# Weight quantization cut into 512-column steps and issued inside the V and U loops of a fused two-layer kernel on eight cores

## The chip, the cores and the metric

The program runs on all 8 cores of one Trainium2 chip, each core on its own eighth of the tokens: for each of 2 sequences, 8 blocks of 130 positions (128 of its own and one more on each side), together 2080 columns. The cores share the inputs and exchange nothing. The metric is the device time in microseconds of the slowest core.

## The reference

The reference is a network of two layers. What matters for the change is the last block, whose two weight matrices are made ternary with one scale each, and the attention-like block ahead of it:

```python
def _L1_attn_ref(x, Wu, bu, Wv, bv, Wo, bo, zero, pos):
    xn = _simple_rmsnorm(x)
    u = jax.nn.silu(jnp.einsum('nbe,de->nbd', xn, Wu) + bu)
    v = jax.nn.silu(jnp.einsum('nbe,de->nbd', xn, Wv) + bv)
    # v is mixed over two neighbouring rows by a causal Toeplitz product: oh
    o = u * o
    out = jnp.einsum('nbd,ed->nbe', o, Wo) + bo + shortcut

def _L1_ffn_ref(x, w1, conv_w, conv_b, w2):
    def weight_quant(w):
        scale = 1.0 / jnp.clip(jnp.mean(jnp.abs(w)), 1e-05)
        return jnp.clip(jnp.round(w * scale), -1, 1) / scale
    # activations are quantized too, then
    # h = xq @ wq1.T, depthwise conv, silu, quantize, h @ wq2.T

x = _layernorm(x + _L0_attn_ref(...))
x = _layernorm(x + _L0_ffn_ref(...))
x = _layernorm(x + _L1_attn_ref(...))
x = _layernorm(x + _L1_ffn_ref(...))
```

w1 and w2 are fp32 matrices of 4096 x 1024 and 1024 x 4096. Each must be read in full for its mean before one element can be quantized.

## The kernel before

The kernel keeps the activations of its columns on chip as X (fp32) and XB (bf16), 128 partitions x 8 channel chunks x 2080 columns, and works in column tiles of `ST` = 416, so `NT` = 5 tiles. Instructions are not emitted at once: every helper of class `K` appends to a list per engine (SP as "sync", PE as "tensor", DVE as "vector", ACT as "scalar", POOL as "gpsimd"), and each engine runs its own list in order. `k.wait(eng, sem, v)` appends a wait to one list. So where a line of Python stands decides what it is queued behind on its engine.

`build_fused` emits, one after the other: phase 1 (attention), phase 2 (the LoRA feed-forward of layer 0, ending in the norm `emit_postln` tagged pl2), the weight quantization, phase 3 (the u/v block), phase 4 (the quantized feed-forward). `_phase_gate` makes all engines wait for a phase's last semaphore.

The quantization is `emit_wquant`, called for w1T (1024 x 4096, 8 chunks of 128 rows x 4096 columns) and then w2T (4096 x 1024, 32 chunks of 128 x 1024). It has a first pass (SP loads a chunk into one of two buffers `wqs`, DVE reduces |w| into a column of `wqp`), a middle piece (PE, DVE and ACT turn the sums into the scale and spread it to all partitions, `wqw`), and a second pass. A chunk of the second pass goes through five operations, each waiting for the one before: SP loads it again; DVE scales it and adds a magic constant (`wqc`); POOL subtracts the constant (`wqi`), which rounds; DVE clamps to -1 and 1; DVE multiplies by the scale (`wqo`, bf16); SP stores it to a buffer in device memory (`w1qd`, `w2qd`) that phase 4 reads. On SP's list the store of a chunk stands ahead of the load of the next one:

```python
        vd = k.dma(q, wstr[b][:], src_h[:, ch, :], f"wq{q}e{b}")
        ...
        k.wait(q, "p4q4", v4)
        k.dma(q, wq_dram[:, ch * width:(ch + 1) * width], wqo[b][:], f"wq{q}o{b}")
```

At the end all five engines wait for the last quantized chunk.

Phase 3 (`emit_phase3`) first makes the RMS statistics of all columns. Then the V loop runs over 2 halves of Wv, each loaded by POOL into `w3w`, and 5 tiles; the U loop does the same for Wu. One pass over a tile is `emit_xn(t)` and 8 output chunks. `emit_xn` has PE broadcast the row of factors, ACT copy it (`a3sb`), and POOL write the eight parts of the normed tile into the one buffer `xn`, which is the front of XB; it waits for all matmuls issued so far (`p3mm`), and PE waits for all eight parts (`p3xnw`). For each output chunk PE then does 8 matmuls into one of two PSUM tiles (`p3psv`), ACT applies silu (`p3u`), and DVE writes or multiplies `g_all`. Behind the U loop POOL loads Wo (`w3o`), and the output loop of 5 x 8 chunks of 16 matmuls adds to X; a norm (pl3) ends the phase.

The lines that the trace names are those of the helpers: L116 a DMA, L120 a matmul, L127 and L128 copies, L132 an activation, L136 `tensor_tensor`, L140 `tensor_scalar`, L144 `scalar_tensor_tensor`, L148 a reduction.

Of the kernel before, what the change touches and what calls it, by code (L numbers as in the profile page):

```python
# [16 lines left out]
DCH = 8  # L17
# [12 lines left out]
DH = 4096  # L30
# [257 lines left out]
def Xc(k, ch, a, b, step=1):  # L288
    return k.t["X"][:, ch * NCOL + a: ch * NCOL + b: step] if step != 1 else \
        k.t["X"][:, ch * NCOL + a: ch * NCOL + b]  # L290
# [416 lines left out]
def io_names(io):  # L707
    return {kk: ap.tensor.name for kk, ap in io.items() if hasattr(ap, "tensor")}
# [308 lines left out]
def emit_phase3(k, io):  # L1017
    X, XB = k.t["X"], k.t["XB"]
    ones1 = k.t["ones1_f"]
# [22 lines left out]
    k.wait("vector", ssem, sval)  # L1042
    k.cp("vector", arow3[0:1, :], ar[0:1, :], inc="p3ar")
    k.wait("tensor", "p3ar", k.val("p3ar"))
    for s in ("ns_qs", "ns_tm", "ns_rb", "ns_rbe", "p3ar"):
        k.wait("gpsimd", s, k.val(s))
    k.pop_scope()

    ps_a = k.ps("p3psa", [128, ST], F32)
    ps_v = [k.ps(f"p3psv{j}", [128, ST], F32) for j in range(2)]  # L1050

    onesb = k.t["ones1_b"]

# [16 lines left out]
    for half in range(2):  # L1070
        k.wait("gpsimd", "p3mx", k.val("p3mx"))
        k.wait("gpsimd", "p3mm", k.val("p3mm"))
        vw = k.dma("gpsimd", ww[:].rearrange("p (c w) -> p c w", c=DCH),
                   io["WvT"].rearrange("(c p) w -> p c w", p=128)[:, :, half * 1024:(half + 1) * 1024],
                   f"p3w{half}")
        k.wait("tensor", f"p3w{half}", vw)
        for t in range(NT):
            a = t * ST
            emit_xn(t)
            for oc in range(8):  # L1080
                pv = ps_v[oc % 2]
                occ = half * 8 + oc
                k.wait("tensor", f"p3ve{oc % 2}", k.val(f"p3ve{oc % 2}"))
                for ch in range(DCH):
                    k.mm(pv[:], ww[:, ch * 1024 + oc * 128: ch * 1024 + (oc + 1) * 128],
                         xn[:, ch * ST:(ch + 1) * ST], start=(ch == 0), stop=(ch == DCH - 1),
                         inc=("p3mm" if ch == DCH - 1 else None))
                k.wait("scalar", "p3mm", k.val("p3mm"))
                k.wait("scalar", f"p3mx{oc % 2}", k.val(f"p3mx{oc % 2}"))
                vsl = k.act(k.t["p3u"][:, (oc % 2) * ST:(oc % 2 + 1) * ST], pv[:], AF.Silu,  # L1090
                            bias=bv[:, occ:occ + 1], inc=f"p3ve{oc % 2}")
                vch = k.t["p3u"][:, (oc % 2) * ST:(oc % 2 + 1) * ST]
                gch = g_all[:, occ * NCOL + a: occ * NCOL + a + ST]
                k.wait("vector", f"p3ve{oc % 2}", vsl)
                vA = k.tsc("vector", gch, vch, ze[:, occ:occ + 1], None, ALU.mult,
                           inc=f"p3mx{oc % 2}")
                k.wait("vector", f"p3mx{oc % 2}", vA)
                k.stt("vector",
                      g_all[:, occ * NCOL + a + 1: occ * NCOL + a + ST: 2],
                      vch[:, 0:ST - 1:2], pe[:, occ:occ + 1],  # L1100
                      g_all[:, occ * NCOL + a + 1: occ * NCOL + a + ST: 2],
                      ALU.mult, ALU.add, inc=f"p3mx{oc % 2}")
    for half in range(2):
        k.wait("gpsimd", "p3mx0", k.val("p3mx0"))
        k.wait("gpsimd", "p3mx1", k.val("p3mx1"))
        k.wait("gpsimd", "p3mm", k.val("p3mm"))
        vw = k.dma("gpsimd", ww[:].rearrange("p (c w) -> p c w", c=DCH),
                   io["WuT"].rearrange("(c p) w -> p c w", p=128)[:, :, half * 1024:(half + 1) * 1024],
                   f"p3wu{half}")
        k.wait("tensor", f"p3wu{half}", vw)  # L1110
        for t in range(NT):
            a = t * ST
            emit_xn(t)
            for oc in range(8):
                pv = ps_v[oc % 2]
                occ = half * 8 + oc
                k.wait("tensor", f"p3ve{oc % 2}", k.val(f"p3ve{oc % 2}"))
                for ch in range(DCH):
                    k.mm(pv[:], ww[:, ch * 1024 + oc * 128: ch * 1024 + (oc + 1) * 128],
                         xn[:, ch * ST:(ch + 1) * ST], start=(ch == 0), stop=(ch == DCH - 1),  # L1120
                         inc=("p3mm" if ch == DCH - 1 else None))
                k.wait("scalar", "p3mm", k.val("p3mm"))
                k.wait("scalar", f"p3mx{oc % 2}", k.val(f"p3mx{oc % 2}"))
                vsl = k.act(k.t["p3u"][:, (oc % 2) * ST:(oc % 2 + 1) * ST], pv[:], AF.Silu,
                            bias=bu[:, occ:occ + 1], inc=f"p3ve{oc % 2}")
                uch = k.t["p3u"][:, (oc % 2) * ST:(oc % 2 + 1) * ST]
                gch = g_all[:, occ * NCOL + a: occ * NCOL + a + ST]
                k.wait("vector", f"p3ve{oc % 2}", vsl)
                k.tt("vector", gch, gch, uch, ALU.mult, inc=f"p3mx{oc % 2}")
    k.wait("tensor", "p3mm", k.val("p3mm"))  # L1130
    k.pop_scope()
    k.wait("gpsimd", "p3mx0", k.val("p3mx0"))
    k.wait("gpsimd", "p3mx1", k.val("p3mx1"))
    k.wait("gpsimd", "p3mm", k.val("p3mm"))
# [6 lines left out]
    for t in range(NT):  # L1141
        a = t * ST
        for oc in range(DCH):
            s = oc % 2
            pv = ps_v[s]
            tsb = k.t["p3u"][:, s * ST:(s + 1) * ST]
            k.wait("tensor", f"p3oe{s}", k.val(f"p3oe{s}"))
            for kc in range(16):
                k.mm(pv[:], wo[:, kc * 1024 + oc * 128: kc * 1024 + (oc + 1) * 128],
                     g_all[:, kc * NCOL + a: kc * NCOL + a + ST],  # L1150
                     start=(kc == 0), stop=(kc == 15),
                     inc=("p3om" if kc == 15 else None))
            k.wait("vector", "p3om", k.val("p3om"))
            k.wait("vector", f"p3xo{s}", k.val(f"p3xo{s}"))
            vt = k.stt("vector", tsb, pv[:], bo[:, oc:oc + 1], Xc(k, oc, a, a + ST),
                       ALU.add, ALU.add, inc=f"p3oe{s}")
            k.wait("gpsimd", f"p3oe{s}", vt)
            k.tt("gpsimd", Xc(k, oc, a, a + ST), tsb, Xc(k, oc, a, a + ST), ALU.add,
                 inc=f"p3xo{s}")
    for s in ("p3xo0", "p3xo1"):  # L1160
        k.wait("tensor", s, k.val(s))
        k.wait("scalar", s, k.val(s))
# [603 lines left out]
    return io  # L1766


def _phase_gate(k, sem, val):
    for eng in K.ENGINES:  # L1770
        k.wait(eng, sem, val)


def build_fused():
    stack = ExitStack()
    nc = bass.Bass("TRN2", target_bir_lowering=False)
    io = declare_io_fused(nc)
    with stack:
        k = K(nc, stack)
        alloc_common(k, io, stream=False)  # L1780
        k.push_scope()
        k.t["X"] = k.sb("X", [128, DCH * NCOL], F32)
        k.t["XB"] = k.sb("XB", [128, DCH * NCOL], BF16)
        emit_load_stream(k, io)
        s1, v1 = emit_phase1(k, io)
        _phase_gate(k, s1, v1)
        k.release_sems(("p1", "ldx"))
        k.dma("sync", io["xspill"], k.t["X"][:], "fsp1")
        k.wait("sync", "fsp1", k.val("fsp1"))
        io["x1ref"] = io["xspill"]  # L1790
        s2, v2 = emit_phase2(k, io)
        for s in ("p2ra0", "p2ra1", "pl_nc", "pl_nm", "pl_na", "pl_abe", "ns_qs",
                  "ns_rbe", "ns_rb", "ns_tm", "ns_rows"):
            k.wait("sync", s, k.val(s))
            k.wait("vector", s, k.val(s))
            k.wait("gpsimd", s, k.val(s))
        emit_wquant(k, io, "w1T", io["w1qd"], DCH, DH, q="sync")
        emit_wquant(k, io, "w2T", io["w2qd"], 32, 1024, q="sync")
        io["wquant_done"] = True
        _phase_gate(k, s2, v2)  # L1800
        k.release_sems(("p2", "dq_", "fsp1"))
        s3, v3 = emit_phase3(k, io)
        _phase_gate(k, s3, v3)
        k.release_sems(("p3",))
        k.dma("sync", io["xspill"], k.t["X"][:], "fsp2")
        k.wait("sync", "fsp2", k.val("fsp2"))
        _phase_gate(k, "fsp2", k.val("fsp2"))
        k.pop_scope()
        io["xstate"] = io["xspill"]
        s4, v4 = emit_phase4(k, io)  # L1810
        k.wait("sync", s4, v4)
        k.finalize()
    return nc, io_names(io)
# [31 lines left out]
```

How the kernel before makes its waits and increments, by code:

```python
    def _post(self, eng, fn, inc, inck):  # L93
        if inc is None:
            self.ops[eng].append(fn)
            return None
        s = self._sem(inc)
        s[1] += inck
        h = s[0]
        self.ops[eng].append(lambda e, fn=fn, h=h, k=inck: fn(e).then_inc(h, k))
        return s[1]
# [1 line left out]
    def wait(self, eng, sem, v):  # L103
        if not v:
            return
        h = self._sem(sem)[0]
        assert v <= self._sem(sem)[1], f"wait beyond emitted incs: {sem} {v}"
        self.ops[eng].append(lambda e, h=h, v=v: e.wait_ge(h, v))
# [50 lines left out]
    def barrier(self, tag):  # L159
        s = self._sem("bar_" + tag)
        h = s[0]
        s[1] += len(self.ENGINES)
        tgt = s[1]
        for eng in self.ENGINES:
            self.ops[eng].append(lambda e, h=h: e.nop().then_inc(h, 1))
        for eng in self.ENGINES:
            self.ops[eng].append(lambda e, h=h, t=tgt: e.wait_ge(h, t))
```

## Time and profile before

| | us |
|---|---|
| median of 2 runs | 6141.24 |
| lowest, highest | 6129.27, 6153.2 |
| the profiled execution: its time | 6129.13 |
| its span on the slowest core (core 5) | 6127.6 |
| spans of the eight cores | 6082.7 to 6127.6 |

The trace is that of core 5. Positions are microseconds from the start of the span. An engine's busy time counts its computing instructions, not its waits and not the issue of DMAs. A row of a timeline shows start, duration, engine, line and operation, and in brackets how long the engine had been idle and what released it. The granted clock is that of TensorE, as a share of full speed.

### The profile page before, as it was taken

What the parts mean: (1) busy time and instruction counts of PE and PEld (TensorE: products, weight loads), DVE (VectorE), ACT (ScalarE), POOL (GpSimd) and SP (SyncE); (2) the same over time, 40 slices, a digit from 0 to 9 for tenths busy, and PEclk for the clock granted to TensorE, in tenths of its full rate; (3) what the DMA queues carried; (4) which work ended last, traced back from release to release, by engine and by line L of the source; (5) the groups of instructions that cost most, each with busy time, mean ns of one, the idle gap of its engine ahead of it and who ended that gap; (6) DMA issues with size and microseconds to landing.
All of it is one profiled execution on the core that took longest, in us unless ns stands there. A gap on an engine that the chain in (4) does not pass through costs nothing.

```text
span 6127.6 us, 38287 instructions; the slowest of 8 cores (6082.7 to 6127.6 us)
## 1 busy us (share of the span) xinstructions
PE 2255.3 (37%) x11808; PEld 1177.0 (19%) x11808; DVE 1899.7 (31%) x2905; ACT 856.0 (14%) x1551; POOL 1426.7 (23%) x944
## 2 busy tenths in 40 slices
PE   1345431662652653000015557513332423324243
PEld 0111110221221221000002223212222322223132
DVE  0013341332332334523213211423323333233332
ACT  0000031332332222100012220300000000000000
POOL 0000040110110113320213332413333333332433
PEclk9665555776776776555557778756666656566566
DMA  9840007004003001434220001040000000000000
GB/s 151 110 62 0 0 25 153 1 0 110 1 1 103 1 0 56 144 123 151 87 57 14 14 14 28 1 173 0 14 14 0 14 0 14 14 0 14 0 14 7
DMA packets 129334, 258.78 MB, mean 42 GB/s; under 512 B 16457, under 2 KB 79058, under 8 KB 124242
## 3 DMA queue, kind: packets, MB, share of 16 engines
q1 hardware_dynamic: 78802, 202.24, 10.6%
q0 software_dynamic: 50336, 54.11, 6.7%
q8 instruction: 102, 1.67, 0.1%
q14 instruction: 94, 0.77, 0.0%
HBM read 268.22 MB, written 42.21 MB: 51 GB/s over the span
## 4 chain that ended last, share of the span: by engine, by line
PE 34%; DVE 19%; DMA 18%; POOL 15%; issue 7%; ACT 5%; SPq 1%; DVEq 0%; ACTq 0%; another core or an unknown queue 0%; POOLq 0%
PE p4pm L120 8%; PE psm L120 8%; PE p3psv L120 6%; POOL p4tB L136 5%; DMA xkv<-xT 4%; POOL p4tA L136 4%; DMA wqsw2T<-w2T 3%; POOL XB L136 3%; DVE p4tA L136 2%; DMA wqsw1T<-w1T 2%; DVE Y L136 2%; DVE X L136 2%; DVE p4cmt L148 2%; DMA qbuf<-qTw 2%; DMA sbuf<-sTe 2%
## 5 line engine op out<-in xcount | busy, mean ns | idle before, releaser
L136 POOL TENSOR_TENSOR Y<-Y,p2asb 128x416 f32<-128x416 f32 x120 | 144.4, 1236 | 1238.5 <-ACT p2bsb L127 1238.5
L120 PE MATMUL p4pm<-p4xq,w1q 128*128 128x260 bf16 x2048 | 262.3, 295 | 400.0 <-DVE p4h L136 316.8
L136 POOL TENSOR_TENSOR p4tB<-p4h,cw 128x2048 f32<-128x2048 bf16 x64 | 297.2, 4644 | 409.8 <-DVE p4h L136 278.1
L120 PE MATMUL p3psv<-XB,w3w 128*128 128x416 bf16 x1280 | 276.5, 386 | 190.7 <-POOL XB L136 190.7
L120 PE MATMUL p4pm<-p4c,w2q 128*128 128x256 bf16 x2048 | 241.8, 284 | 229.6 <-DVE p4c L140 229.6
L120 PEld LDWEIGHTS p4pm<-p4xq,w1q 128*128 128x128 bf16 x2048 | 209.5, 104 | 456.4 <-issue 407.9
L120 PEld LDWEIGHTS p4pm<-p4c,w2q 128*128 128x128 bf16 x2048 | 207.5, 102 | 267.4 <-issue 235.1
L136 POOL TENSOR_TENSOR XB<-X,a3sb 128x416 bf16<-128x416 f32 x160 | 164.5, 1061 | 303.4 <-ACT a3sb L127 303.4
L120 PE MATMUL psm<-VB,w2b 128*128 128x416 bf16 x960 | 214.5, 372 | 14.5 <-ACT t1s L127 14.5
L136 DVE TENSOR_TENSOR p4tA<-p4tA,p4tB 128x2048 f32<-128x2048 f32 x64 | 146.7, 2292 | 234.9 <-POOL p4tB L136 234.8
L123 PE MATMUL p4pt<-idenb,p4c 128*128 128x128 bf16 x512 | 64.7, 306 | 417.2 <-ACT p4c L132 334.1
L120 PEld LDWEIGHTS p3psv<-XB,w3w 128*128 128x128 bf16 x1280 | 137.4, 108 | 327.3 <-issue 252.2
L136 POOL TENSOR_TENSOR p4tA<-p4c,p4rb 128x2048 f32<-128x2048 bf16 x32 | 130.5, 4077 | 299.6 <-ACT p4rb L127 232.2
L136 POOL TENSOR_TENSOR X<-X,asb_pl 128x416 f32<-128x416 f32 x120 | 154.6, 1322 | 185.9 <-ACT bsb_pl L127 185.9
L120 PE MATMUL psm<-XB,w2b 128*128 128x416 bf16 x960 | 191.4, 343 | 14.2 <-ACT t1s L127 14.2
L120 PE MATMUL pskv<-xkv,qkvT 128*128 128x512 bf16 x256 | 107.4, 595 | 242.3 <-DMA xkv<-xT 242.0
L136 DVE TENSOR_TENSOR X<-X,bsb_pl 128x416 f32<-128x416 f32 x120 | 151.5, 1329 | 84.4 <-POOL X L136 84.4
L136 DVE TENSOR_TENSOR p4h<-p4pm,p4rb 128x260 bf16<-128x260 f32 x256 | 109.0, 428 | 186.0 <-PE p4pm L120 155.3
L136 DVE TENSOR_TENSOR Y<-Y,p2bsb 128x416 f32<-128x416 f32 x120 | 120.5, 1004 | 126.3 <-POOL Y L136 126.3
L120 PE MATMUL psl<-XB,laT 128*32 128x416 bf16 x120 | 27.8, 382 | 351.9 <-DVE w2b L144 351.9
L148 DVE TENSOR_REDUCE p4cmt<-p4pt 128x1 f32<-128x1024 bf16 (+1 forms) x88 | 107.7, 1224 | 155.2 <-PE p4pt L123 155.2
L144 DVE SCALAR_TENSOR_TENSOR X<-psm,biasA,X 128x416 f32<-128x416 f32 x120 | 78.1, 651 | 248.4 <-PE psm L120 248.4
(243 smaller groups left out, 4263.9 us busy)
## 6 DMA issues: line engine op xcount, KB each, us to landing
xkv<-xT POOLq DMA_DIRECT2D x32, 1024.0 KB, 15.2
wqsw1T<-w1T SPq DMA_DIRECT2D x16, 2048.0 KB, 10.1
wqsw2T<-w2T SPq DMA_DIRECT2D x64, 512.0 KB, 3.7
qbuf<-qTw SPq DMA_DIRECT2D x96, 256.0 KB, 4.2
sbuf<-sTe SPq DMA_DIRECT2D x96, 256.0 KB, 4.6
xspill<-X SPq DMA_DIRECT2D x2, 8320.0 KB, 27.3
X<-xin SPq DMA_DIRECT2D x1, 8320.0 KB, 49.2
xrb<-xspill SPq DMA_DIRECT2D x5, 1664.0 KB, 10.0
```

What stands on the lines that cost most here:

```text
L120: e.matmul(o, l, r, start=s, stop=p), inc, 1)
L123: return self._post("tensor", lambda e, o=out, i=in_, d=iden: e.transpose(o, i, d), inc, 1)
L136: e.tensor_tensor(o, a, b, p), inc, 1)
L144: e.scalar_tensor_tensor(o, a, s, b, p0, p1), inc, 1)
L148: e.tensor_reduce(o, i, AXX, p, apply_absolute_value=a), inc, 1)
```

## The change

The quantization is no longer emitted between phase 2 and phase 3. A new function `wquant_steps` returns it as a list of small Python functions, of which each emits one step; the chunks are 512 columns wide for both matrices (`U = 512`), there are two load buffers and one output buffer `wqo`, and the operations of a chunk and their order on each list are those of `emit_wquant`. `drain_wq(k, n)` emits the next n steps of the list, or all. `emit_phase3` builds the list (w1T, then w2T), emits 6 steps behind each tile's output chunks in the V loop and in the U loop, and all that are left behind the U loop; then every engine waits for all of the quantization's semaphores. The call in the output loop comes after the list has been removed. Ahead of the V loop all engines, not POOL alone, now wait for the semaphores of the statistics, since the buffers of the quantization take their place.

```diff
--- before.py
+++ after.py
@@ -1042,12 +1042,24 @@
     k.wait("vector", ssem, sval)
     k.cp("vector", arow3[0:1, :], ar[0:1, :], inc="p3ar")
     k.wait("tensor", "p3ar", k.val("p3ar"))
-    for s in ("ns_qs", "ns_tm", "ns_rb", "ns_rbe", "p3ar"):
-        k.wait("gpsimd", s, k.val(s))
+    stat_sems = ("ns_qs", "ns_sqv", "ns_rows", "ns_tmz", "ns_tm", "ns_tmc", "ns_sq2",
+                 "ns_rc", "ns_sq2e", "ns_rb", "ns_rbe", "p3ar")
+    fence = ("sync", "tensor", "vector", "scalar", "gpsimd") if io.get("wquant_on") \
+        else ("gpsimd",)
+    for eng in fence:
+        for s in stat_sems:
+            k.wait(eng, s, k.val(s))
     k.pop_scope()
 
     ps_a = k.ps("p3psa", [128, ST], F32)
     ps_v = [k.ps(f"p3psv{j}", [128, ST], F32) for j in range(2)]
+
+    if io.get("wquant_on"):
+        k.push_scope()
+        k.t["wq_ps"] = k.ps("wqps3", [128, 128], F32)
+        steps = wquant_steps(k, io, "w1T", io["w1qd"], DCH, DH, q="sync")
+        steps += wquant_steps(k, io, "w2T", io["w2qd"], 32, 1024, q="sync")
+        k.t["wq_steps"] = steps
 
     onesb = k.t["ones1_b"]
 
@@ -1100,6 +1112,7 @@
                       vch[:, 0:ST - 1:2], pe[:, occ:occ + 1],
                       g_all[:, occ * NCOL + a + 1: occ * NCOL + a + ST: 2],
                       ALU.mult, ALU.add, inc=f"p3mx{oc % 2}")
+            drain_wq(k, 6)
     for half in range(2):
         k.wait("gpsimd", "p3mx0", k.val("p3mx0"))
         k.wait("gpsimd", "p3mx1", k.val("p3mx1"))
@@ -1127,8 +1140,17 @@
                 gch = g_all[:, occ * NCOL + a: occ * NCOL + a + ST]
                 k.wait("vector", f"p3ve{oc % 2}", vsl)
                 k.tt("vector", gch, gch, uch, ALU.mult, inc=f"p3mx{oc % 2}")
+            drain_wq(k, 6)
     k.wait("tensor", "p3mm", k.val("p3mm"))
     k.pop_scope()
+    if io.get("wquant_on"):
+        drain_wq(k)
+        for s in ("wq_a", "wq_1", "wq_2", "wq_3", "wq_4", "wq_m", "wq_m2", "wq_t",
+                  "wq_r", "wq_b", "wq_e", "wq_o0"):
+            for eng in K.ENGINES:
+                k.wait(eng, s, k.val(s))
+        k.pop_scope()
+        k.t.pop("wq_steps", None)
     k.wait("gpsimd", "p3mx0", k.val("p3mx0"))
     k.wait("gpsimd", "p3mx1", k.val("p3mx1"))
     k.wait("gpsimd", "p3mm", k.val("p3mm"))
@@ -1157,6 +1179,7 @@
             k.wait("gpsimd", f"p3oe{s}", vt)
             k.tt("gpsimd", Xc(k, oc, a, a + ST), tsb, Xc(k, oc, a, a + ST), ALU.add,
                  inc=f"p3xo{s}")
+        drain_wq(k, 8)
@@ -1766,6 +1789,15 @@
     return io
 
 
+def drain_wq(k, n=10**9):
+    steps = k.t.get("wq_steps")
+    while steps:
+        if n <= 0:
+            return
+        steps.pop(0)()
+        n -= 1
+
+
 def _phase_gate(k, sem, val):
     for eng in K.ENGINES:
         k.wait(eng, sem, val)
@@ -1789,19 +1821,13 @@
         k.wait("sync", "fsp1", k.val("fsp1"))
         io["x1ref"] = io["xspill"]
         s2, v2 = emit_phase2(k, io)
-        for s in ("p2ra0", "p2ra1", "pl_nc", "pl_nm", "pl_na", "pl_abe", "ns_qs",
-                  "ns_rbe", "ns_rb", "ns_tm", "ns_rows"):
-            k.wait("sync", s, k.val(s))
-            k.wait("vector", s, k.val(s))
-            k.wait("gpsimd", s, k.val(s))
-        emit_wquant(k, io, "w1T", io["w1qd"], DCH, DH, q="sync")
-        emit_wquant(k, io, "w2T", io["w2qd"], 32, 1024, q="sync")
-        io["wquant_done"] = True
         _phase_gate(k, s2, v2)
         k.release_sems(("p2", "dq_", "fsp1"))
+        io["wquant_on"] = True
+        io["wquant_done"] = True
         s3, v3 = emit_phase3(k, io)
         _phase_gate(k, s3, v3)
-        k.release_sems(("p3",))
+        k.release_sems(("p3", "wq_"))
         k.dma("sync", io["xspill"], k.t["X"][:], "fsp2")
         k.wait("sync", "fsp2", k.val("fsp2"))
         _phase_gate(k, "fsp2", k.val("fsp2"))
@@ -1842,3 +1868,99 @@
     if FUSED:
         return kernel_fused(**inputs)
     return kernel_unfused(**inputs)
+
+
+def wquant_steps(k, io, which, wq_dram, nch, width, q="sync"):
+    MAGIC = 12582912.0
+    onescol = k.t["onescol_f"]
+    ones1 = k.t["ones1_f"]
+    iden = k.t["iden_f"]
+    U = 512
+    nu = (nch * width) // U
+    upc = width // U
+    wstr = [k.sb(f"wqs{which}{j}", [128, U], F32) for j in range(2)]
+    wqo = k.sb(f"wqo{which}", [128, U], BF16)
+    parts = k.sb(f"wqp{which}", [128, nu], F32)
+    scr = k.sb(f"wqc{which}", [128, U], F32)
+    scri = scr[:]
+    mgt = k.sb(f"wqg{which}", [128, 1], F32)
+    sm = k.sb(f"wqm{which}", [1, 16], F32)
+    swpp = k.sb(f"wqw{which}", [128, 2], F32)
+    src_h = io[which].rearrange("(c p) m -> p c m", p=128)
+
+    def su(u):
+        return src_h[:, u // upc, (u % upc) * U:(u % upc + 1) * U]
+    steps = []
+
+    def init():
+        k.memset("gpsimd", mgt[:], MAGIC, inc="wq_mg")
+        k.wait("gpsimd", "wq_mg", k.val("wq_mg"))
+    steps.append(init)
+
+    def p1(u):
+        b = u % 2
+        if u >= 2:
+            k.wait(q, "wq_a", k.val("wq_a") - 1)
+        vd = k.dma(q, wstr[b][:], su(u), f"wq_d{b}")
+        k.wait("vector", f"wq_d{b}", vd)
+        k.red("vector", parts[:, u:u + 1], wstr[b][:], ALU.add, absval=True, inc="wq_a")
+    for u in range(nu):
+        steps.append(lambda u=u: p1(u))
+
+    def mid():
+        ps_s = k.t["wq_ps"]
+        k.wait("tensor", "wq_a", k.val("wq_a"))
+        k.mm(ps_s[0:nu, 0:1], parts[:, 0:nu], onescol[:], start=True, stop=True, inc="wq_m")
+        k.wait("vector", "wq_m", k.val("wq_m"))
+        k.cp("vector", parts[0:nu, 0:1], ps_s[0:nu, 0:1], inc="wq_m2")
+        k.wait("tensor", "wq_m2", k.val("wq_m2"))
+        k.tr(ps_s[0:1, 4:4 + nu], parts[0:nu, 0:1], iden[0:nu, 0:nu], inc="wq_t")
+        k.wait("vector", "wq_t", k.val("wq_t"))
+        k.red("vector", sm[0:1, 0:1], ps_s[0:1, 4:4 + nu], ALU.add, inc="wq_r")
+        k.wait("vector", "wq_r", k.val("wq_r"))
+        k.tsc("vector", sm[0:1, 1:2], sm[0:1, 0:1], 1.0 / (nch * 128 * width), 1e-5,
+              ALU.mult, ALU.max, inc="wq_r")
+        k.wait("vector", "wq_r", k.val("wq_r"))
+        k.recip(sm[0:1, 2:3], sm[0:1, 1:2], inc="wq_r")
+        k.wait("tensor", "wq_r", k.val("wq_r"))
+        k.mm(ps_s[:, 1:2], ones1[:], sm[0:1, 2:3], start=True, stop=True)
+        k.mm(ps_s[:, 2:3], ones1[:], sm[0:1, 1:2], start=True, stop=True, inc="wq_b")
+        k.wait("scalar", "wq_b", k.val("wq_b"))
+        k.cp("scalar", swpp[:, 0:1], ps_s[:, 1:2], inc="wq_e")
+        k.cp("scalar", swpp[:, 1:2], ps_s[:, 2:3], inc="wq_e")
+        vwe = k.val("wq_e")
+        for eng in ("vector", "gpsimd", q):
+            k.wait(eng, "wq_e", vwe)
+        k.wait(q, "wq_a", k.val("wq_a"))
+    steps.append(mid)
+
+    def p2(u):
+        b = u % 2
+        if u >= 2:
+            k.wait(q, "wq_1", k.val("wq_1") - 1)
+        vd = k.dma(q, wstr[b][:], su(u), f"wq_e{b}")
+        k.wait("vector", f"wq_e{b}", vd)
+        if u >= 1:
+            k.wait("vector", "wq_2", k.val("wq_2"))
+        v1 = k.tsc("vector", scr[:], wstr[b][:], swpp[:, 0:1], MAGIC, ALU.mult, ALU.add,
+                   inc="wq_1")
+        k.wait("gpsimd", "wq_1", v1)
+        if u >= 1:
+            k.wait("gpsimd", "wq_4", k.val("wq_4"))
+        v2 = k.tt("gpsimd", scri, scr[:], mgt[:].broadcast_to([128, U]), ALU.subtract,
+                  inc="wq_2")
+        k.wait("vector", "wq_2", v2)
+        v3 = k.tsc("vector", scri, scri, 1.0, -1.0, ALU.min, ALU.max, inc="wq_3")
+        k.wait("vector", "wq_3", v3)
+        if u >= 1:
+            k.wait("vector", "wq_o0", k.val("wq_o0"))
+        v4 = k.tsc("vector", wqo[:], scri, swpp[:, 1:2], None, ALU.mult, inc="wq_4")
+        k.wait(q, "wq_4", v4)
+        k.dma(q, wq_dram[:, u * U:(u + 1) * U], wqo[:], "wq_o0")
+    for u in range(nu):
+        steps.append(lambda u=u: p2(u))
+
+    def fin():
+        k.wait(q, "wq_o0", k.val("wq_o0"))
+    steps.append(fin)
+    return steps
```

## Rows read from the trace of the kernel before

**Rows 1.** The spans and clocks of the cores: the median of each die.

```profile
die 0 (median of its cores): 6100.0 us, clock 0.639
die 1 (median of its cores): 6110.4 us, clock 0.640
```

**Rows 2.** The page: busy time of each engine; the chain that ended last.

```profile
PE 2255.3 (37%) x11808; PEld 1177.0 (19%) x11808; DVE 1899.7 (31%) x2905; ACT 856.0 (14%) x1551; POOL 1426.7 (23%) x944
...
PE 34%; DVE 19%; DMA 18%; POOL 15%; issue 7%; ACT 5%; SPq 1%; DVEq 0%; ACTq 0%; another core or an unknown queue 0%; POOLq 0%
```

**Rows 3.** Windows: stretch, length, busy PE PEld DVE ACT POOL, clock, DMA, GB/s.

```profile
2494.00:3141.00 647.00, 2.76 (x14) 2.30 (x14) 202.01 (x168) 0.44 (x4) 116.84 (x42) 0.50 0.38 130
...
3526.00:3541.00 15.00, 14.06 (x65) 6.95 (x65) 4.15 (x7) 4.87 (x9) 0.19 (x1) 0.82 0.00 1
...
3750.00:3790.00 40.00, 39.65 (x218) 21.70 (x219) 8.46 (x13) 0.00 (x0) 13.31 (x13) 0.96 0.00 1
```

**Rows 4.** Timeline, SP, at both ends of the quantization: start, duration, what.

```profile
2494.32 20.16 SPq L116 DMA_DIRECT2D wqsw1T<-w1T  x4
...
3140.47 0.33 SPq L116 DMA_DIRECT2D bu<-bu  x1
```

**Rows 5.** The chain in order of time, one U pass: start, duration, what.

```profile
3541.58 8.19 POOL XB L136 x8
3550.01 13.96 PE p3psv L120 x64
3565.31 8.19 POOL XB L136 x8
```

**Rows 6.** Timeline, DVE, from one U pass to the next.

```profile
3541.09 0.59 DVE L136 TENSOR_TENSOR g_all<-g_all,p3u 128x416 bf16<-128x416 bf16 x1 [0.81 <-ACT p3u L132]
3553.81 0.59 DVE L136 TENSOR_TENSOR g_all<-g_all,p3u 128x416 bf16<-128x416 bf16 x1 [12.13 <-ACT p3u L132]
```

**Rows 7.** Quantization tiles: ns min/median/max, first and last start us, form.

```profile
L148 DVE TENSOR_REDUCE wqpw1T<-wqsw1T x8: 4419/4420/4421, 2504.8 to 2553.3; 128x1 f32<-128x4096 f32 x8
L140 DVE TENSOR_SCALAR wqcw1T<-wqsw1T,wqww1T x8: 2352/2353/2354, 2569.4 to 2744.5; 128x4096 f32<-128x4096 f32 x8
...
L136 POOL TENSOR_TENSOR wqiw1T<-wqcw1T,wqgw1T x8: 7012/7012/7013, 2571.9 to 2747.1; 128x4096 f32<-128x4096 f32 x8
...
L148 DVE TENSOR_REDUCE wqpw2T<-wqsw2T x32: 1219/1220/1222, 2766.7 to 2849.9; 128x1 f32<-128x1024 f32 x32
L140 DVE TENSOR_SCALAR wqcw2T<-wqsw2T,wqww2T x32: 752/753/754, 2857.9 to 3133.6; 128x1024 f32<-128x1024 f32 x32
...
L136 POOL TENSOR_TENSOR wqiw2T<-wqcw2T,wqgw2T x32: 1892/1892/1893, 2858.8 to 3134.6; 128x1024 f32<-128x1024 f32 x32
L140 DVE TENSOR_SCALAR wqiw2T<-wqiw2T x32: 693/694/695, 2860.8 to 3136.6; 128x1024 f32<-128x1024 f32 x32
```

**Rows 8.** Timeline, the middle piece of w2, from last reduction to scale.

```profile
2849.93 1.22 DVE L148 TENSOR_REDUCE wqpw2T<-wqsw2T 128x1 f32<-128x1024 f32 x1 [1.46 <-DMA wqsw2T<-w2T]
...
2854.15 0.22 ACT L127 COPY wqww2T<-wqpsw2T 128x1 f32<-128x1 f32 x2 [293.34 <-PE wqpsw2T L120]
```

**Rows 9.** DMA issues: count, KB each on chip, median us from issue to landing.

```profile
wqsw1T<-w1T SPq DMA_DIRECT2D x16, 2048.0 KB, 10.1
wqsw2T<-w2T SPq DMA_DIRECT2D x64, 512.0 KB, 3.7
qbuf<-qTw SPq DMA_DIRECT2D x96, 256.0 KB, 4.2
...
w2qd<-wqow2T SPq DMA_DIRECT2D x32, 256.0 KB, 2.1
...
w3o<-WoT POOLq DMA_DIRECT2D x1, 4096.0 KB, 26.8
```

**Rows 10.** The tile qbuf, a load of 256 KB in rows of 2 KB.

```profile
DMA to landing us min/median/max: 2.6/4.2/6.1
```

**Rows 11.** The tile asb_pl: POOL's multiply of the norms, beside DVE's add.

```profile
L136 POOL TENSOR_TENSOR X<-X,asb_pl x120: 1053/1409/1418, 845.6 to 3986.8; 128x416 f32<-128x416 f32 x120
```

## The prediction

> **What bounds the kernel now.** I began with the clocks and spans of the cores: both dies stand at the same granted clock, so the profiled execution is undisturbed [rows 1]. Its own time is 6129.13 us for a span of 6127.6 on the slowest core; the runs of before have a median of 6141.24, 12 us above it.
>
> The page's shares come next. No engine is busy for even 40% of the span, and the chain that ended last passes from PE to DVE, DMA and POOL [rows 2]. The kernel is thus bound by hand-overs, stage after stage, and a change must be judged by what waits last in its stage. Two stages count here.
>
> The quantization of the weights is the stretch from the first load at 2494.32 us to the bias load at 3140.47, or 646.2 us [rows 4]. In it PE works 2.8 us, DVE 202 and POOL 117 [rows 3]: every chunk goes alone through load, DVE, POOL, DVE, DVE, store. Nothing else of the program lies beside it.
>
> The V and U loops come second, twenty passes of some 24 us. One pass is a chain as well: POOL writes xn for 8.2 us, PE multiplies for 14 us, POOL begins the next xn [rows 5]. POOL idles under PE; DVE has nothing for 12.1 us, from its last g_all to the next, while xn is made and PE starts [rows 6].
>
> **What is moved.** The quantization leaves the gap between phases 2 and 3 and is cut into steps of 512 columns. Each matrix has 4,194,304 elements, so 64 chunks, in place of 8 for w1 and 32 for w2. A matrix gives init, 64 first-pass steps (load and |w| sum), mid, 64 second-pass steps, fin: 131; both give 262. The two loops call the drain 5 passes x 2 halves x 2 times with 6 steps, so 120 steps lie between passes. The other 142 come in one piece behind the U loop, and every engine waits for their semaphores before Wo is loaded. The drain in the output loop finds an empty list.
>
> In order: the ten V calls take init and 59 first-pass steps of w1. Call 11 takes the last 5 and mid. Calls 12 to 20 take 54 second-pass steps. The tail has the last 10 of w1, fin, and the whole of w2.
>
> **Price of a second-pass step.** On SP, load(u) stands behind store(u-1), and this store waits for the last DVE operation of chunk u-1. Hence no load runs ahead, before or after. The eight w1 chunks of 4096 columns start their first DVE operation 25.0 us apart ((2744.5-2569.4)/7), the 32 of w2 with 1024 columns 8.89 us apart ((3133.6-2857.9)/31) [rows 7]. The straight line through both gives 5.25 ns a column and 6.2 us at 512 columns. Taking w2's chunk apart gives the same [rows 7, 9]. The lengths of the operations go by the line through the w1 and w2 forms, DVE's by 0.52 ns a column, POOL's by 1.67. DVE 0.75 becomes 0.49, POOL 1.89 becomes 1.04, DVE 0.69 becomes 0.43, the last DVE operation goes as the first; the load's landing of 3.7 becomes 2.65 by the line through 10.1 us for 2 MB and 3.7 for 512 KB; the hand-overs of about 1 us stay. So 128 steps cost 794 us of chain in place of 8 x 25.0 + 32 x 8.9 = 485: the smaller chunk alone adds 309, since landing and hand-overs don't shrink with it. This is the term that decides.
>
> Its bounds are the landing of 256 KB. Below stands the 2.1 us of the 256 KB store; above, the 4.2 us of the 256 KB dequantization loads [rows 9], which also are 128 rows of 2 KB but run beside a sister load. A single such load lies nearer to their minimum of 2.6 [rows 10]. I take 2.65; the ends make the step 5.65 or 7.75.
>
> **Price of a first-pass step.** Two loads are in flight. Starts are 6.93 us apart at 4096 columns ((2553.3-2504.8)/7) and 2.68 at 1024 ((2849.9-2766.7)/31) [rows 7], so 1.97 at 512. The same bounds of the landing give 1.7 and 2.75.
>
> **Removed:** the 646 us stretch, all of it exposed. Phase 3's statistics then start right behind phase 2's norm.
>
> **The ten V calls: 0.** SP has two chunks loaded ahead. DVE takes 6 reductions of 0.69 us (1.22 at 1024, 4.42 at 4096 [rows 7]), the last four at the pace of two pairs of 3.9 us, and is through about 9 us after its last g_all. The next g_all is 12.1 us away [rows 6], so the work lies under POOL's xn. Were that cover gone, it would be up to 9 us a call. Their loads share the DMA engines with two loads of w3w at most, 1 MB each time; Wo's 8 MB of fp32 come in 26.8 us [rows 9], so 3.4 us each at most, which stays in the range alone.
>
> POOL could slow beside DVE. Beside DVE's two-input adds, a POOL multiply rises from 1053 (its least) to 1409 ns (its median) [rows 11]. If the reductions did that to all eight multiplies of xn, it were 2.85 us a call, 29 us in all. I take nothing, since the reduction reads one tile, and keep 29 in the range. By the Trainium skill ("SBUF — State Buffer", Who interferes with whom) a DVE instruction with two SBUF inputs contends with a GpSimd instruction that reads SBUF, and tensor_reduce never does. With that the term would be 0, and with the raised row 29; of reductions beside POOL no row of before shows anything.
>
> **Call 11: 12 us.** Five reductions end about 8.3 us after the last g_all. mid takes 3.2 us more (2851.15 to 2854.37 in w2 [rows 8]), and it stands on PE's queue ahead of the broadcast that POOL's next xn waits for. The two add up to 11.5, and with that broadcast and its copy to 12.
>
> **Calls 12 to 19: 33 us each, 264 us.** Here six POOL subtractions stand on POOL's in-order queue ahead of xn(t+1), each waiting for DVE. They can't run under PE either: the drain is emitted behind the pass's last g_all on DVE, so the first DVE operation of the block begins when PE has just ended. From there the sixth starts 5 x 6.2 = 31 us later and POOL is free 0.49 + 0.21 + 1.04 us after that, 32.8. Only then comes xn, which now begins 0.1 us before this point [rows 5, 6]. Late with it are PE, ACT and DVE, for PE waits for all of xn. The first load of each block is prefetched, which is in this count. The last two DVE operations of a block lie beside the first of xn; did they hold POOL up, it were 0.9 us a block, 7 in all, kept in the range.
>
> **Tail, 630 us:** call 20 and the last ten steps of w1, 15 x 6.2 + 3 = 96; fin 2; first load 2.7; 64 x 1.97 = 126; mid 3.4; 64 x 6.2 = 397; last landing 2. The three small landings are the 2.1 us of a store [rows 9] and the load above. After it come Wo's load and the output loop as now.
>
> The waits of the fence cost nothing: all engines but POOL only learn what PE's statistics already ended, and each waits for xn anyhow.
>
> **Sum:** -646 + 0 + 12 + 264 + 630 = +260 us; 6129 + 260 = 6389 us for an execution like the profiled one, 6401 beside the median. I say 6395.
>
> **Rivals.**
> (a) The steps do hide. For it: POOL is idle under PE for 15 us of each U pass, and DVE is mostly idle. Against it: the position of the blocks in the queues, above. The decisive point is the exposed time of a second-pass block: if it were nil, the sum is -646 + 12 + 630 and 6125 us, no change; up to about 16 us a block it stays within 2% (8 x 16 - 4 = 124), and I find 33. Chance 0.05. Faster by over 2% would need the tail to be shorter besides, by 120 us, so each tail step under 4.7 us; only loads that overtake the stores would do this. Chance 0.01.
> (b) The load of 2 KB rows lands like the dequantization's, 4.2 us. Exposed are 40 + 15 + 64 second-pass loads x 1.55 = 184 and 65 first-pass steps x 0.78 = 50: 6389 + 234 = 6625 us. For it: the same row length and size; against it: w2's loads with nothing but a store beside them show 3.7 at twice the bytes. Chance 0.08.
> (c) The longer gaps cool TensorE. A U pass runs at a granted clock of 0.82 [rows 3], a mix of 1.2 and 2.4 GHz after 10 us of idling. Were the whole burst at the lower level, it would take 14 x 0.82 / 0.5 = 23 us: 9 more in each of 8 blocks, 72 us, so 6461 us. Against it: the first 40 us of the output loop, begun after Wo's load of 26.8 us [rows 9], run at 0.96 [rows 3], which is about 3 us at the lower level, no more than a pass has now. Chance 0.06.
>
> **How the numbers follow.** The plain case has 0.80, by its own terms: the step between 5.9 and 6.8 us moves it by -40 to +80, POOL's slowing by up to 29. Range 6310 to 6500: it takes in (c) and the plain case, and leaves out (a) and (b) but for their edges. About 2% is what a measurement of this kernel can tell from no change. Slower by over 2% 0.94, within 2% 0.05, faster by over 2% 0.01.
>
> **What would show it.** The changed kernel should have: phase 3 beginning near 2494 us; U passes 57 us apart where they were 24, V passes still 24; second-pass steps of 6.2 us; a stretch without PE of some 600 us ahead of Wo's load; PE's bursts still 14 us. U passes near 24 us apart would refute the queue argument, a step of 4 us or of 8 the price. A V pass of 30 us would say that the first pass isn't hidden.

## The result: 5% slower

| | us |
|---|---|
| median of the changed kernel, 11 runs | 6436.67 (6412.86 to 6549.99) |
| median of before beside it, 10 runs | 6133.61 (6112.06 to 6172.93) |
| ratio | 1.0497, 95% interval 1.0468 to 1.0527 |
| span of the profiled execution, slowest core (core 1) | 6435.1 |

The kernel lost 303 us; the prediction was 6395 us, range 6310 to 6500. The trace of after shows core 1, that of before core 5. Both dies stand at a clock of 0.633, as they stood alike before. The highest time, 6549.99 us, is of an execution in which one die showed a lower clock (0.611 to 0.619) than the other, and the ratio leaves it out.

The quantization's tiles after, the lines that answer to [rows 7] (ns min/median/max, first and last start, form):

```profile
L140 DVE TENSOR_SCALAR wqcw1T<-wqsw1T,wqww1T x64: 479/486/489, 2895.8 to 3477.7; 128x512 f32<-128x512 f32 x64
L136 POOL TENSOR_TENSOR wqcw1T<-wqcw1T,wqgw1T x64: 1038/1039/1040, 2896.4 to 3478.4; 128x512 f32<-128x512 f32 x64
L140 DVE TENSOR_SCALAR wqcw1T<-wqcw1T x64: 426/427/1195, 2897.5 to 3479.6; 128x512 f32<-128x512 f32 x64
...
L148 DVE TENSOR_REDUCE wqpw2T<-wqsw2T x64: 685/686/687, 3485.6 to 3603.5; 128x1 f32<-128x512 f32 x64
L140 DVE TENSOR_SCALAR wqcw2T<-wqsw2T,wqww2T x64: 485/486/489, 3610.5 to 4022.5; 128x512 f32<-128x512 f32 x64
```

In the part that stands alone, w2's, a second-pass step takes (4022.5-3610.5)/63 = 6.54 us and a first-pass step (3603.5-3485.6)/63 = 1.87. The operations have the lengths read off the lines through the old ones: 486, 1039, 427 ns.

The chain in order of time (start, duration, what): a V pass, then the broken rhythm of the U passes, then the way to Wo. It answers to [rows 5].

```profile
2580.52 8.33 POOL XB L136 x8
2589.09 14.02 PE p3psv L120 x64
2604.50 8.32 POOL XB L136 x8
...
2931.12 8.56 POOL XB L136 x8
2939.92 12.70 PE p3psv L120 x64
2988.69 8.56 POOL XB L136 x8
2997.49 12.93 PE p3psv L120 x64
3046.50 8.55 POOL XB L136 x8
...
4028.07 26.27 DMA w3o<-WoT
4054.79 114.61 PE p3psv L120 x640
```

V passes stand 24.0 us apart (2580.52 to 2604.50), as before; U passes with second-pass steps 57.6 and 57.8 us apart, where they were 23.7 [rows 5]. And for some 650 us ahead of Wo's load PE has next to nothing to do. The windows of after (columns as in [rows 3]) show this and the output loop's first 40 us:

```profile
3380.00:4028.00 648.00, 1.59 (x7) 1.29 (x7) 156.61 (x309) 0.22 (x2) 83.13 (x81) 0.50 0.25 74
4054.79:4094.79 40.00, 40.00 (x217) 21.83 (x218) 8.46 (x13) 0.00 (x0) 13.11 (x13) 0.95 0.00 0
```

Where the time went, each term as the difference of intervals between chain rows of the two traces:

| term | predicted | measured |
|---|---|---|
| quantization between the phases | -646 | -647 |
| ten V calls | 0 | 0 |
| call 11, five reductions and the middle piece | 12 | 14 |
| eight blocks of six between U passes | 264 | 276 |
| tail behind the U loop | 630 | 647 |
| four loads of w3w | 0 (range +7) | 20 |
| sum (of the terms before rounding) | 260 | 308 |

The first term is the way from phase 2's last addition to the first load of w3w: 695.8 us before, 48.8 after. The 308 is between one core each; the medians say 303.

### The profile page after: what moved, and what is told of

It is laid out like the page before. It is cut to its first block, busy times and chain, and to the rows that moved or that the text cites. A ratio compares the mean times of both kernels' runs of the same rounds, so it can differ in the third digit from the quotient of the medians.

```text
span 6435.1 us, 40038 instructions; the slowest of 8 cores (6378.5 to 6435.1 us)
## 1 busy us (share of the span) xinstructions
PE 2244.2 (35%) x11808; PEld 1178.2 (18%) x11808; DVE 1971.7 (31%) x3257; ACT 856.0 (13%) x1551; POOL 1445.1 (22%) x1032
## 4 chain that ended last, share of the span: by engine, by line
PE 32%; DMA 19%; DVE 19%; POOL 14%; issue 8%; ACT 5%; SPq 1%; another core or an unknown queue 1%; DVEq 1%; POOLq 0%; ACTq 0%
PE p4pm L120 8%; PE psm L120 7%; PE p3psv L120 6%; POOL p4tB L136 5%; DMA wqsw2T<-w2T 4%; DMA xkv<-xT 4%; POOL p4tA L136 4%; DMA wqsw1T<-w1T 3%; POOL XB L136 3%; DVE p4tA L136 2%; DMA qbuf<-qTw 2%; DVE Y L136 2%; DVE X L136 2%; DVE p4cmt L148 2%; PE p4pt L123 1%
## 5 line engine op out<-in xcount | busy, mean ns | idle before, releaser
L120 PE MATMUL p3psv<-g_all,w3o 128*128 128x416 bf16 x640 | 114.6, 343 | 447.5 <-DMA w3o<-WoT 447.5
L136 POOL TENSOR_TENSOR XB<-X,a3sb 128x416 bf16<-128x416 f32 x160 | 167.2, 1077 | 229.1 <-ACT a3sb L127 229.1
L127 ACT CAST XB<-X 128x416 bf16<-128x416 f32 x162 | 82.8, 537 | 801.3 <-POOL X L136 626.9
L136 POOL TENSOR_TENSOR wqcw2T<-wqcw2T,wqgw2T 128x512 f32<-128x512 f32 x64 | 66.5, 1039 | 478.2 <-DVE wqcw2T L140 478.2
L136 POOL TENSOR_TENSOR wqcw1T<-wqcw1T,wqgw1T 128x512 f32<-128x512 f32 x64 | 66.5, 1039 | 445.1 <-DVE wqcw1T L140 445.1
```

Of the source, the lines that this page charges most:

```text
L120: e.matmul(o, l, r, start=s, stop=p), inc, 1)
L127: return self._post(eng, lambda e, o=out, i=in_: e.copy(o, i), inc, 1)
L136: e.tensor_tensor(o, a, b, p), inc, 1)
```

## The experiments

The theory: the loss is the price of a small serial step, paid 119 times in the open, and only the first pass of w1 found cover. (The 119 are 40 second-pass steps between passes, 15 of w1 and 64 of w2 behind the loop; the first load of each block is already there.) The rivals name the position between the passes, TensorE or the DMA rate as the cause. All edits are to the changed kernel. Each experiment was compared with the kernel before on its own chip, whose median was 6108 us for both sets of four; the ratios and the distances from before count, not the bare times.

**Everything ahead of the V loop.**

```diff
         k.t["wq_steps"] = steps
+        drain_wq(k)
```

> All 262 steps are issued in one piece ahead of the V loop; chunks, operations and their order are those of the change. Theory (the loss is the price of many small serial steps, and only the first pass of w1 hides in the V loop): 128 second-pass steps x 6.54 us = 837, 128 first-pass steps x 1.87 = 239, some 15 for the two middle pieces and ends, together 1090 us in place of the 646 removed: 6134 + 444 = 6580 us, 140 slower than the change. V and U passes 24 us, the loads of w3w back at 13 us. Rival (the loss comes from the quantization getting in the way of the loops): with the loops free again the time falls to about that of before, 6134 us.

Measured: 6539.85 us, 432 above before, ratio 1.070 (1.067 to 1.073); expected were 446 above. The chain, where the stretch ends and w3w is loaded:

```profile
2508.47 4.70 DMA wqsw1T<-w1T
...
3585.94 14.97 DMA w3w<-WvT
...
3720.62 12.77 DMA w3w<-WvT
```

The stretch is 3585.94 - 2508.47 = 1077 us, against 646 before for the same arithmetic. That is the cost of the chunk size alone, with nothing beside it. The rival that blames interference with the loops would have had the time of before; it falls. The four loads of w3w, now with nothing beside them, take 15.0, 12.8, 12.9 and 13.0 us. Putting the steps into the loops gained 129 us of these 432 (432 - 303), which the parts add up to: 59 first-pass steps of 1.87 us hide (110), the eight blocks save their first load and last operations (48 x 6.54 - 276 = 38), and the loads of w3w cost 20, together 128.

**Second pass of w1 wholly behind the U loop.**

```diff
-            drain_wq(k, 6)
+            if half == 0 and t == 0:
+                drain_wq(k, 6)
```

> The U loop drains only in its first pass, so the 54 second-pass steps that lay between U passes stand behind the loop. Theory (a block of six is exposed in full, less the first load, which is there already, and the two last DVE operations): the eight blocks give back 276 us, and their 48 steps cost 48 x 6.54 = 314 behind the loop, with one w3w load 4 us quicker: 6437 + 34 = 6471 us. Rival (half of each block lies beside PE's or ACT's work): the steps behind the loop would cost 314 and the loop give back 157 or less, 6590 us.

Measured: 6454.65 us, 346 above before, ratio 1.056 (1.0529 to 1.0591), its interval just above that of the change (1.0468 to 1.0527). Expected were 337 above before; half-hidden blocks would have given some 456. So whether the 48 steps stand between U passes or behind the loop makes little difference, 43 us (346 - 303) for eight blocks: they hid nothing there but the first load and the last two DVE operations of a block.

**Chunks of 1024 columns.**

```diff
-    U = 512
+    U = 1024
+    wstr, wqo, scr = k.t["wq_sh"]   # one set of buffers for both matrices
```

> Chunks of 1024 columns for both matrices, in place of 512; the buffers of w1 and w2 are the same ones so that they fit. 134 steps, drained at the same places. Theory (the price is landing plus hand-overs per chunk): 64 second-pass steps x 8.7 = 557 us in place of 128 x 6.54 = 837; less 48 for first loads and last operations that hide, plus 20 for the two middle pieces, 20 for the loads of w3w and 5 for first-pass blocks that just fail to hide: 554 exposed in place of 646, 6134 - 92 = 6042 us. Rival (the position between passes is what costs, whatever the chunk): near 6437 us.

Measured: 6027.14 us, 81 below before, ratio 0.9867 (0.9830 to 0.9903); expected were 92 below. Doubling the chunk takes 384 us off the change and turns its sign, with 6 steps behind each pass as there. But this does not separate the number of steps from their place, since with half as many steps other ones lie in the loops: second-pass steps of w1 already between V passes, and the first pass of w2, which the change has behind the U loop, between U passes. The starts of xn show both (V passes with second-pass steps, then U passes with first-pass steps):

```profile
2727.44 9.09 POOL XB L136 x8
...
2798.88 9.09 POOL XB L136 x8
...
3124.78 8.20 POOL XB L136 x8
...
3148.74 8.20 POOL XB L136 x8
```

V passes with a block are 71 us apart, U passes with first-pass steps 24. The cheaper second pass is worth 280 of the 384 us (837 - 557, the sizes of the expectation); the other hundred is mainly w2's first pass, 64 x 1.87 = 120 us in the open in the change, which finds cover here. What the chunk size costs by itself is shown by the first experiment.

**Loads ahead of stores.** In the second pass, with the same two buffers and the first two loads issued together:

```diff
         v1 = k.tsc("vector", scr[:], wstr[b][:], swpp[:, 0:1], MAGIC, ALU.mult, ALU.add,
                    inc="wq_1")
+        if u + 2 < nu:
+            k.wait(q, "wq_1", v1)
+            vds[u + 2] = k.dma(q, wstr[b][:], su(u + 2), f"wq_e{b}")
         k.wait("gpsimd", "wq_1", v1)
```

> Second pass only: the load of chunk u+2 is issued when the first DVE operation of chunk u is done, ahead of the store of chunk u, with the same two buffers. Theory (2.9 us of landing and 0.5 of SP's issue stand in the chain of each step): the step falls from 6.54 to the 3.0 us of its DVE-POOL-DVE-DVE chain; 40 + 15 + 64 = 119 exposed steps give back 3.5 us each, 417 us: 6020 us. Rival (the DMA engines' rate limits the loads, as they land later beside each other): 384 KB moved per step at the 130 to 180 GB/s of the old stretch is 2.2 to 3 us, no more than the chain, so this rival would show as a step above 3.5 us, 6080 us or more.

Measured: 6005.23 us, 103 below before, ratio 0.9837 (0.9794 to 0.9880); expected were 114 below. One step in the timeline (start, duration, engine, operation, idle time before it):

```profile
3400.31 0.49 DVE L140 TENSOR_SCALAR wqcw2T<-wqsw2T,wqww2T 128x512 f32<-128x512 f32 x1
3400.87 0.33 SPq L116 DMA_DIRECT2D wqsw2T<-w2T  x1
3401.00 1.04 POOL L136 TENSOR_TENSOR wqcw2T<-wqcw2T,wqgw2T 128x512 f32<-128x512 f32 x1 [2.00 <-DVE wqcw2T L140]
3402.14 0.43 DVE L140 TENSOR_SCALAR wqcw2T<-wqcw2T 128x512 f32<-128x512 f32 x1 [1.35 <-POOL wqcw2T L136]
3402.75 0.49 DVE L140 TENSOR_SCALAR wqow2T<-wqcw2T,wqww2T 128x512 bf16<-128x512 f32 x1 [0.18 <-DVE wqcw2T L140]
3403.31 0.33 SPq L116 DMA_DIRECT2D w2qd<-wqow2T  x1
3403.34 0.49 DVE L140 TENSOR_SCALAR wqcw2T<-wqsw2T,wqww2T 128x512 f32<-128x512 f32 x1
```

The load is issued while POOL's subtraction is still to come, and the next chunk's first operation follows the last one of this chunk at once: 3.03 us a step where it was 6.54. The 3.5 us that are gone are load, issue and hand-over. SP's order alone was worth 406 us (303 + 103), at 512 columns. The rival, the DMA rate, would have shown as a step above 3.5 us.

**No POOL operation.**

```diff
-        v2 = k.tt("gpsimd", scri, scr[:], mgt[:].broadcast_to([128, U]), ALU.subtract, ...)
-        v3 = k.tsc("vector", scri, scri, 1.0, -1.0, ALU.min, ALU.max, inc="wq_3")
-        v4 = k.tsc("vector", wqo[:], scri, swpp[:, 1:2], None, ALU.mult, inc="wq_4")
+        v3 = k.tsc("vector", scri, scr[:], MAGIC, 1.0, ALU.subtract, ALU.min, inc="wq_3")
+        v4 = k.tsc("vector", wqo[:], scri, -1.0, swpp[:, 1:2], ALU.max, ALU.mult, inc="wq_4")
```

> POOL's subtraction is gone from the second pass: DVE subtracts and takes the minimum in one operation, and takes the maximum and multiplies in the next, so that DVE still has three operations and the result is the same; nothing else differs from the change. Theory (a block is exposed in full because POOL's in-order queue holds xn back): xn starts at once, the block of 6 x 5.2 us on DVE lies beside xn and PE's first four chunks, and a U pass grows by some 12 us in place of 34; the 79 steps of the tail fall by 1.35 us each: 8 x 22 + 107 = 283 us off the change, 20 us above before. Rival (the block is exposed because DVE itself holds up g_all, wherever POOL stands): a block gives back only its shorter chain, 6 x 1.35 = 8 us, and the total is 8 x 8 + 107 = 171 off the change, 132 us above before.

Measured: 6191.0 us, 83 above before, ratio 1.0142 (1.0103 to 1.0182): between the 20 of the theory and the 132 of the rival. The timeline of a U block shows why:

```profile
2884.87 8.91 POOL L136 TENSOR_TENSOR XB<-X,a3sb 128x416 bf16<-128x416 f32 x8 [15.72 <-ACT a3sb L127]
2884.89 1.33 DVE L140 TENSOR_SCALAR wqcw1T<-wqsw1T,wqww1T 128x512 f32<-128x512 f32 x1
2886.32 1.09 DVE L140 TENSOR_SCALAR wqcw1T<-wqcw1T 128x512 f32<-128x512 f32 x1
...
2915.32 0.49 DVE L140 TENSOR_SCALAR wqow1T<-wqcw1T,wqww1T 128x512 bf16<-128x512 f32 x1 [0.18 <-DVE wqcw1T L140]
2915.72 1.09 DVE L136 TENSOR_TENSOR g_all<-g_all,p3u 128x416 bf16<-128x416 bf16 x2
...
2927.01 8.92 POOL L136 TENSOR_TENSOR XB<-X,a3sb 128x416 bf16<-128x416 f32 x8 [33.23 <-ACT a3sb L127]
```

xn now starts together with the block, not behind it, so POOL's queue was what held it. But DVE's block of 31 us is then next: g_all waits for it till 2915.72, PE stands after four chunks, and the pass takes 42.1 us (2884.87 to 2927.01), 18 more than before where I had expected 12. The other passes take 41 to 43.5 us, but for one of 31 whose block lies beside a load of w3w. In all 220 us are given back (303 - 83), of the 283 expected.

The 16 us that such a pass gives back (57.6 - 42.1) are not all POOL's queue, for the block has become shorter too. These are its first and its last operation in the change:

```profile
2895.76 0.48 DVE L140 TENSOR_SCALAR wqcw1T<-wqsw1T,wqww1T 128x512 f32<-128x512 f32 x1
...
2932.64 1.03 DVE L140 TENSOR_SCALAR wqow1T<-wqcw1T,wqww1T 128x512 bf16<-128x512 f32 x1 [0.18 <-DVE wqcw1T L140]
```

There a block lasts 37.9 us on DVE, here 30.9 (2884.89 to 2915.81), and 11.2 us after its end the next xn begins. An estimate from these rows: with the change's block and only DVE's queue in the way a pass would take 37.9 + 11.2 = 49 us, 25 more than before, and POOL's queue adds the last 8 or 9 of the 34. So POOL's queue is what ends last, as the prediction has it, but DVE's alone would have cost about three quarters of the same price.

**Both edits.**

```diff
+        if u + 2 < nu:
+            k.wait(q, "wq_1", v1)
+            vds[u + 2] = k.dma(q, wstr[b][:], su(u + 2), f"wq_e{b}")
+        v3 = k.tsc("vector", scri, scr[:], MAGIC, 1.0, ALU.subtract, ALU.min, inc="wq_3")
```

> Both edits together: no POOL operation in the second pass, and loads issued two chunks ahead of the stores. Theory: a step is bound by DVE's 1.9 us chain or by half of landing plus first operation, 2.0 us; the block ends some 12 us after the last g_all, as xn does, but DVE's two-tile-port operations and POOL's multiplies wait for each other, so that a U pass grows by about 5 us; tail 79 steps x 2.0. From the change: 8 x (34.5 - 5) + 79 x 4.54 = 595 off, 292 us below before, ratio 0.952. Rival (DMA rate: two loads and a store per pair of steps cannot come at that pace): a step of 2.6 us or more, 50 us above that.

Measured: 5852.94 us, 255 below before, ratio 0.9583 (0.9562 to 0.9603); expected were 292 below. U passes grow by at most 5 us. In the tail a step takes 2.5 us in place of 2.0, nearly the rival's 2.6, but not for its reason; over 79 steps that is 40 us, about what is missing:

```profile
3351.15 0.43 DVE L140 TENSOR_SCALAR wqcw2T<-wqcw2T 128x512 f32<-128x512 f32 x1
3352.61 0.49 DVE L140 TENSOR_SCALAR wqow2T<-wqcw2T,wqww2T 128x512 bf16<-128x512 f32 x1 [1.03 <-DMA w2qd<-wqow2T]
```

DVE waits for the store of the chunk before: there is one output buffer, and its landing of 1.8 us plus an operation of 0.5 and the hand-overs is the new step. The loads land after 3.0 us as elsewhere, so the DMA rate is not the limit.

**The quantization's loads kept away from w3w's.** SP waits for w3w before it loads on, and the steps behind a half's fifth pass move behind the next half's load:

```diff
         k.wait("tensor", f"p3w{half}", vw)
+        k.wait("sync", f"p3w{half}", vw)
+        if half > 0:
+            drain_wq(k, 6)
```

> In the change the four loads of w3w land after 15 to 20 us in place of 13. Here SP issues none of the quantization's loads while w3w is loaded in the V loop and ahead of the U loop: it waits for w3w first, and the six steps behind the fifth pass of a half are issued behind the next half's load; beside the fourth load only one store of 128 KB is left. Theory (the core's own loads on the same DMA engines hold w3w up): the first three land after 13 to 14 us, 12 to 17 us off the change. Rival (traffic of the other cores on the shared memory): they stay at 17 to 19 us, since the other cores are at other places of their program, and the time stays that of the change.

Measured: 6400.12 us, 292 above before, ratio 1.0485 (1.0455 to 1.0515), which the timing can't tell from the change. The chains can. First the four loads of the change (core 1), then those of this kernel (core 3):

```profile
2536.51 18.59 DMA w3w<-WvT
...
2675.36 19.88 DMA w3w<-WvT
...
2817.22 18.05 DMA w3w<-WuT
...
3104.57 17.34 DMA w3w<-WuT
```

```profile
2519.21 14.21 DMA w3w<-WvT
...
2653.14 13.08 DMA w3w<-WvT
...
2788.16 13.11 DMA w3w<-WuT
...
3072.22 13.95 DMA w3w<-WuT
```

73.9 us become 54.4. Over the eight cores the four loads take 52 to 54 us in sum in the kernel before, 64 to 74 in the change and 53 to 61 here. In this kernel all cores reach these loads within 16 us of each other, each counted from its own start, and all hold their quantization back there, so this doesn't separate the core's own loads from its neighbours'. That the quantization's loads are the cause is shown; whether the own core's or the others' stays open.

**A version that beats both.** Both first passes stand ahead of both second passes, with four load buffers, two output buffers, no POOL operation, and 13 steps a pass, of which in the U loop four lie between output chunks:

```diff
-            drain_wq(k, 6)
+            drain_wq(k, 13)      # V loop
...
+                if oc in (0, 1, 3, 5):
+                    drain_wq(k, 1)
-            drain_wq(k, 6)
+            drain_wq(k, 9)       # U loop
```

> A version to beat both: the steps of the two matrices stand in the order first pass w1, first pass w2, both middle pieces, second pass w1, second pass w2; four load buffers, loads four chunks ahead, two output and two scratch buffers, no POOL operation; 13 steps behind each V pass, and in each U pass one step behind the output chunks 0, 1, 3 and 5 and nine behind the last. Theory: V passes stay near 24 us, the middle pieces cost 12, a U pass grows by some 10 us because 27 DVE operations and POOL's xn wait for each other, the loads of w3w cost 20 as in the change, nothing is left behind the loops: -646 + 12 + 100 + 20 + up to 20 = about -500 us against before, ratio 0.918. Rival (DMA rate or DVE in the V passes, 13 steps don't fit into the 12 us without g_all): V passes of 30 us or more, ratio 0.93 or above.

Measured: 5579.69 us, 528 below before, ratio 0.9144 (0.9104 to 0.9184). The timeline of its U loop, POOL alone:

```profile
2887.99 9.47 POOL L136 TENSOR_TENSOR XB<-X,a3sb 128x416 bf16<-128x416 f32 x8 [21.18 <-ACT a3sb L127]
2919.16 9.47 POOL L136 TENSOR_TENSOR XB<-X,a3sb 128x416 bf16<-128x416 f32 x8 [21.70 <-ACT a3sb L127]
...
3163.95 1.21 POOL L116 DMA_DIRECT2D w3o<-WoT  x1 [37.65 <-DMA w2qd<-wqo]
```

A U pass takes about 31 us with 13 steps in it, 7.5 more than before, and Wo's load starts at 3163.95, which was 3723.10 in before's trace. Of the quantization's 646 us some 118 are left (646 - 528). The run changes several things at once and does not say what each is worth.

## Why the prediction was right, and where its sizes were off

**The bound.** That the stretch was a chain and not a busy engine, and that its length is count times (landing + hand-overs + operations), is what the run with everything ahead shows: DVE and POOL have the work they had, and the stretch grew from 646 to 1077 us.

**The step.** Predicted 6.2 us, measured 6.54. The operations were exact. The load lands after 3.0 us (median) for w1 and 2.9 for w2, not 2.65, and the rest of the 0.34 is hand-over. The term that was mis-sized is the landing: the straight line through 2 MB and 512 KB puts 256 KB too low. Why is open, for with the size the rows became shorter too (16, 4 and 2 KB), and no run separates the two. At 119 exposed steps 0.34 us is 40 us; the cheaper first pass and PE's shorter bursts give some of it back, so that blocks and tail together are 29 us above the prediction (12 + 17), of 48 in all. The measured step lies between the 5.9 and 6.8 us of the prediction's plain case.

**The first pass.** Predicted 1.97 us, measured 1.87; hidden in the V loop, as the 24.0 us from pass to pass show. POOL's xn took 8.32 us beside the reductions, as much as in before's V passes, where no reduction lay beside it; the 29 us kept in the range for slowing did not come. By the Trainium skill ("SBUF — State Buffer", Who interferes with whom) a reduction never contends with GpSimd; the trace agrees.

**The blocks.** 33 us predicted, 34.5 measured (276/8). The position argument was right, POOL's queue ends last, but it was incomplete: I named POOL's queue and costed nothing for DVE's. That queue held the pass for 18 us in the run without POOL, with a block of 31 us, and would hold it for some 25 with the change's own block (the estimate there). It was hidden behind the first cause, and so did no harm to the number; whoever had expected to win 34 us a block by freeing POOL would have been wrong.

**The tail.** 630 predicted, 647 measured, by the same step price.

**The loads of w3w.** This term I had bounded at 3.4 us each for two loads, from the bytes alone, and left out of the sum. It is 20 us over four: quantization loads lie beside the load ahead of the U loop and the one inside it as well. The step that failed is the bound: it took a load's delay as the bytes beside it over the full rate. By that rule the two loads of 256 KB ahead of the first are 1.7 us (0.5 of 8 MB in 26.8 us), and they cost 4.3 (18.59 against 14.32); the four cost 4.2 to 6.6 each. The 7 us kept in the range did not cover the 20, and the range held because it was wide enough for the step's price.

**TensorE.** Rival (c) did not come: a burst after the long gap is no slower (12.7 to 13.2 us against 14.0 in [rows 5]), the granted clock in it is 0.90 (2939.90 to 2952.70) where it was 0.82, and the output loop's first 40 us run at 0.95 after 650 us with next to no matmul, against 0.96 in [rows 3].

**The other rivals.** (a) is refuted by the U passes of 57 us and by the second experiment, (b) by landings of 3.0 and not 4.2 us. Its time has a slip of 2 us: 6389 + 234 is 6623, not 6625.

## What to carry to other kernels

Before work is cut finer to fit into gaps, price one piece: what in it doesn't shrink with its size (here 4 us of landing and hand-over in 6.5) is paid once more for every cut. Then look at what follows the piece on each of its engines' queues, on all of them, since behind the first queue that holds the next stage up there is often a second. And where load and store of a chunk share a queue, issue the next load ahead of this store: here that order was worth 406 us.

## What the runs showed of the hardware

A `tensor_scalar` of DVE beside POOL's multiplies takes 1.0 to 1.3 us in place of 0.43 to 0.49, and POOL's eight multiplies of xn grow with the number of such operations beside them: in the U loop 8.19 us with none, 8.56 with two (the change), 8.91 with four or five (the run without POOL's subtraction), 9.47 with eight (the last version). Reductions do nothing of the kind: in the V loop the eight take 8.32 us with and without them. By the Trainium skill ("SBUF — State Buffer", Who interferes with whom) `tensor_scalar` can take the port pair that it shares with GpSimd, and whoever comes second waits for the whole instruction; the trace agrees for DVE, whose operations then last about one POOL multiply (1.06 us). For POOL it does not show a wait for a whole operation of 0.43 us: with eight beside them the eight multiplies lose 0.16 us each (9.47 - 8.19 over 8).

A load of 4 MB issued by POOL takes 12.9 to 14.3 us on the eight cores of the kernel before, and 14.6 to 19.9 in the change, where SP issues one to six loads of 256 KB just ahead of it or while it lands; how much of that is the core's own traffic is open.
